# Mixture-of-experts phase: 64 slots a tile, fp32 products in TensorE's column halves, sums kept in PSUM

**Profile.** The page is one execution under the profiler, slowest core; times in us unless marked ns, Lnnn a source line. Parts: engine busy times, 40 slices in busy tenths (PEclk is TensorE's granted clock), DMA queues, the critical chain, the costliest instruction groups (busy, mean ns, idle before and its releaser), DMA issues. The chain is left out here.

```text
span 4128.8 us, 68727 instructions
## 1 busy us (share of the span) xinstructions
PE 3319.5 (80%) x24243; PEld 1925.2 (47%) x24544; DVE 2791.7 (68%) x3813; ACT 2102.0 (51%) x2591; POOL 413.7 (10%) x162
## 2 busy tenths in 40 slices
PE   0477989898989898999436878778698697988887
PEld 0464656565656565655222433434343344444443
DVE  8927787878797978785371667667241334288988
ACT  5416676767676767674322454555201023165655
POOL 0000000000000000000001133243100000033332
PEclk9968999999999999999667878888899898999999
DMA  3414040404040403130205434345512201186765
GB/s 129 145 80 154 24 132 16 145 7 142 7 141 15 132 26 121 42 105 23 94 18 181 149 116 142 119 128 152 203 41 94 95 1 64 61 326 249 258 244 213
DMA packets 140362, 468.22 MB, mean 113 GB/s; under 512 B 15563, under 2 KB 36555, under 8 KB 134507
## 3 DMA queue, kind: packets, MB, share of 16 engines
q1 hardware_dynamic: 138862, 461.83, 33.4%
q0 software_dynamic: 1344, 4.26, 0.4%
HBM read 426.13 MB, written 19.99 MB: 108 GB/s over the span
## 5 line engine op out<-in xcount | busy, mean ns | idle before, releaser
L705 DVE TENSOR_TENSOR xh_prob_low<-xh_prob 128x1024 bf16<-128x1024 f32 x512 | 625.7, 1226 | 178.1 <-ACT xh_prob L599 178.1
L599 ACT ACTIVATE xh_prob<-xh_ps 128x1024 f32<-128x1024 f32 x512 | 522.9, 1024 | 272.8 <-PE xh_ps L505 260.9
L502 PE MATMUL xh_ps<-xh_v_parts,xh_prob 128*128 (+1 forms) x4096 | 422.0, 220 | 0.3 <-DVE xh_prob_low L705 0.3
L505 PE MATMUL xh_ps<-xh_v_parts,xh_prob_low 128*128 (+1 forms) x4096 | 409.0, 192 | 0.0
L492 PE MATMUL xh_ps<-xh_q_low_max,xh_k_high_one 128*128 128x512 bf16 x1024 | 389.0, 380 | 18.3 <-ACT xh_q_low_max L592 12.0
L502 PEld LDWEIGHTS xh_ps<-xh_v_parts,xh_prob 128*128 128x128 bf16 x4096 | 367.9, 97 | 57.9 <-DVE xh_prob_low L705 0.4
L574 ACT CAST xh_prob<-xh_ps 128x1024 bf16<-128x1024 f32 x384 | 375.8, 1014 | 27.1 <-PE xh_ps L481 22.3
L505 PEld LDWEIGHTS xh_ps<-xh_v_parts,xh_prob_low 128*128 128x128 bf16 x4096 | 362.1, 98 | 57.5
L1509 PE MATMUL tk_ps<-tk_keys,tk_qs 65*128 65x512 f32 x512 | 287.3, 708 | 113.7 <-ACT tk_scores L1566 94.8
L490 PE MATMUL xh_ps<-xh_q_high,xh_k_parts 128*128 128x512 bf16 x896 | 340.6, 380 | 4.1 <-ACT xh_prob L599 4.1
L444 PE MATMUL xh_ps<-xh_ctx,x_wk 128*128 128x512 bf16 x1033 | 251.5, 388 | 62.9 <-DVE xh_k_parts L651 49.5
(11 more groups left out here) (465 smaller groups left out, 5372.7 us busy)
## 6 DMA issues: line engine op xcount, KB each, us to landing
xh_ctx<-ctx_parts SPq DMA_DIRECT2D x132, 768.0 KB, 4.3
tk_ctx<-ctxN SPq DMA_DIRECT2D x80, 768.0 KB, 4.2
moe_wg<-E_rg SPq DMA_DIRECT2D x22, 2048.0 KB, 7.9
moe_wu<-E_ru SPq DMA_DIRECT2D x22, 2048.0 KB, 7.9
moe_wd<-E_rd SPq DMA_DIRECT2D x22, 2048.0 KB, 8.3
tk_keys<-topk_keys SPq DMA_DIRECT2D x66, 520.0 KB
xh_k_high_one<-xh_k_parts SPq DMA_DIRECT2D x256, 64.0 KB, 2.0
ssm_context<-ctxT SPq DMA_DIRECT2D x16, 768.0 KB, 5.5
```

Source lines behind the costliest of these rows:

```text
L502: pe.matmul(ps[:, b, at:at + 2 * XE + 1], phigh[u][:, h, t * P:(t + 1) * P], vv[:, gt, h, 0:2 * XE + 1], start=(first and at == 0), stop=F ...
L505: ins = pe.matmul(ps[:, b, at + XE:at + 2 * XE + 1], plow[u][:, h, t * P:(t + 1) * P], vv[:, gt, h, XE:2 * XE + 1], start=False, stop=last ...
L599: act.activation(prob[u][:, :, :], ps[:, 2 + 2 * (u % 2):4 + 2 * (u % 2), :], ACT.Exp, scale=XSCALE).then_inc(p_ready, 1)
L705: dve.tensor_tensor(plow[u][:, :, :], prob[u][:, :, :], phigh[u], ALU.subtract).then_inc(p_low, 1)
```

**Old kernel.**

| what | before |
|---|---|
| time, median of 3 runs | 4121.19 us (4117.82 to 4132.44) |
| profiled execution, its own time | 4130.45 us |
| profiled execution, span | 4128.8 us |
| TensorE busy over the span | 3319.5 us (80%) |
| VectorE, ScalarE, GpSimd busy | 2791.7, 2102.0, 413.7 us |
| expert loop's gate weight loads | 22 |
| 60 us from 3840 us: TensorE, VectorE, ScalarE, GpSimd busy | 51.70, 53.21, 37.76, 22.39 us |
| same 60 us: granted TensorE clock, DMA rate | 0.91, 256 GB/s |
| highest DMA rate in a slice of 16 us of the expert phase | 405 GB/s |
| shared expert, 3526 to 3600 us: TensorE busy | 72.59 of 74.00 us |

**Task.**

```python
def _L1_ffn_ref(hidden_states, gate_w, shared_gate_w, ..., routed_down_w):
    ...
    g = _grouped_mm(sorted_x, routed_gate_w, tokens_per_expert)
    u = _grouped_mm(sorted_x, routed_up_w, tokens_per_expert)
    d = _grouped_mm(jax.nn.silu(g) * u, routed_down_w, tokens_per_expert)
    inv = jnp.argsort(order)
    routed_out = d[inv]
    return (shared_out + routed_out).reshape(b, s, h)
x = x + _L1_ffn_ref(_layernorm(x, axis=-1), L1_ffn_gate_w, ...)
```

**Modification.** A tile has 64 slots. The weights stay fp32 and go into the products as they are loaded, from three sets of buffers; the splitting into bf16 parts is gone, and with it all work of GpSimd in this phase. Each product with 64 stationary columns is issued in pairs, one into PSUM partitions 0 to 63 and one into 64 to 127. The shared expert's sum stays in PSUM banks 0 to 3 and all tiles add to it there; X is read once, at the end. The plan (counting, ranking) is interleaved with the shared expert's products. The loop runs in turns of three tiles, with the number of turns rounded up.

```diff
+SLOTS = 64
+SETS = 3
-        wp = [ph.sb("wg_parts", [P, 2, DC, FE], BF16), ph.sb("wu_parts", [P, 2, DC, FE], BF16),
-              ph.sb("wd_parts", [P, 2, FCE, D], BF16)]
+        aT = ph.sb("aT", [P, FCE, T])
...
+            with sp.Fori(1, rounds) as i:
+                for u in range(SETS):
+                    e = expert(bass.ds(SETS * i + u, 1))
+                    for m, used in enumerate((s["up_g_done"], s["up_u_done"], s["down_done"])):
+                        sp.wait_ge(used, SETS * i + u - SETS + 1)
                         load(e, u, m)
...
+            pe.wait_ge(s["shared_loaded"], 48)
+            shared_up(0)
             pe.wait_ge(s["hot_ready"], 1)
...
+            shared_up(1)
+            pe.wait_ge(s["count_out"], 1)
...
-                for a in range(2):
-                    for c in range(DC):
+                for c in range(DC):
+                    for a in range(2):
                         for t in range(NT):
-                            ins = pe.matmul(ps[:, 4 + a, c * P:(c + 1) * P], xsp[:, a, t, c * P:(c + 1) * P],
-                                            sel[:, t, :], start=(t == 0), stop=(t == NT - 1))
+                            ins = pe.matmul(ps[:, X_BANK, c * SLOTS:(c + 1) * SLOTS], xsp[:, a, t, c * P:(c + 1) * P],
+                                            sel[:, t, :], start=(a + t == 0), stop=(a == 1 and t == NT - 1))
...
-                for half in range(2):
-                    for c in range(DC):
-                        for a, w in TERMS:
-                            ins = pe.matmul(ps[:, 2 * m + half, :], xep[:, a, c, :],
-                                            wp[m][:, w, c, half * 512:(half + 1) * 512],
-                                            start=(c == 0 and a + w == 0), stop=(c == DC - 1 and a == 1))
+                pe.wait_ge(w_loaded[m][u], 16 * i + 16)
+                for c in range(DC):
+                    for k in range(2):
+                        ins = pe.matmul(ps[HALF[k], G_BANK + m, :], xe[:, c, :],
+                                        whole[u][m][:, c, k * 512:(k + 1) * 512],
+                                        start=(c == 0), stop=(c == DC - 1), skip_group_check=True)
...
                     for a in range(2):
-                        ins = pe.matmul(ps[:, 4 + t, :], selT[:, t * P:(t + 1) * P], dp[:, a, :],
-                                        start=(a == 0), stop=(a == 1))
+                        ins = pe.matmul(ps[:, OUT_BANK + t, :], selT[:, t * P:(t + 1) * P], dp[:, a, :],
+                                        start=False, stop=last and a == 1, skip_group_check=True)
...
-                    pe.wait_ge(s["spread_added"], j + 1)
                     gather(j + 1)
+                    pe.wait_ge(s["h_ready"], j + 1)
+                    for k in range(FCE // 2):
+                        ins = pe.transpose(ps[:, G_BANK + k // 2, k % 2 * P:(k % 2 + 1) * P], hh[:, k * P:(k + 1) * P], ident[:, :])
+                        if k % 2:
+                            ins.then_inc(s["hT_done"], 1)
...
+                    for c in range(FCE // 2):
+                        if c % 2 == 0:
+                            pe.wait_ge(hT_ready[c // 2], j + 1)
+                        for k in range(2):
+                            ins = pe.matmul(ps[HALF[k], DOWN_BANK, :], hT[:, c, HALF[k]],
+                                            whole[u][2][:, k * (FCE // 2) + c, :],
+                                            start=(c == 0), stop=(c == FCE // 2 - 1), skip_group_check=True)
...
-            link(dve.tensor_scalar(turns[:, :], startb[0:1, NE:NE + 1], 0.5, 0.25, ALU.mult, ALU.add))
+            link(dve.tensor_scalar(turns[:, :], startb[0:1, NE:NE + 1], 1.0 / SETS, 1.0 / SETS, ALU.mult, ALU.add))
...
-            add_spread(2 * n2)
+            dve.wait_ge(s["spread"], SETS * rounds + 1)
+            dve.tensor_tensor(X[:, :, :], ps[:, OUT_BANK:OUT_BANK + NT, :], X[:, :, :], ALU.add)
-        @block.gpsimd
-        def _(pool):
...
```

More of the change, by code:

```diff
@@ L2312, in experts @@
             "hot_ready", "count_done", "count_out", "start_done", "plan_ready", "expert_done", "table_ready",
[L2313 to L2321, removed]
+            "g_done", "g_silu", "a_ready", "shared_done", "rank_done", "slots_ready", "slots_done", "slots_read",
+            "sel_ready", "selT_ready", "gathered", "xe_ready", "up_g_done", "up_u_done", "silu_ready", "h_ready",
+            "hT_done", "down_done", "down_high", "down_low", "spread", "chain")}
+        hT_ready = [ph.sem(f"hT_ready{k}") for k in range(2)]
+        w_loaded = [[ph.sem(f"{m}{u}_loaded") for u in range(SETS)] for m in ("gate", "up", "down")]
         sources = ("E_rg", "E_ru", "E_rd")
-        def halves(m, half):
-            n = (DC, DC, FCE)[m] // 2
-            return slice(half * n, (half + 1) * n)
+        OUT_BANK, X_BANK, G_BANK, U_BANK, DOWN_BANK = 0, 4, 5, 6, 7
+        HALF = [slice(0, SLOTS), slice(SLOTS, 2 * SLOTS)]
         block = ph.ctx.enter_context(nc.Block())
@@ L2351, in load @@
                              ).then_inc(w_loaded[m][u], 16)
[L2353 to L2366, removed]
+            for u in range(SETS):
+                e = expert(slice(u, u + 1))
+                for m in range(3):
+                    if u == SETS - 1:
+                        if m == 0:
+                            sp.wait_ge(s["g_done"], FCE)
+                        if m == 2:
+                            sp.wait_ge(s["shared_done"], 1)
+                    load(e, u, m)
+            with sp.Fori(1, rounds) as i:
+                for u in range(SETS):
+                    e = expert(bass.ds(SETS * i + u, 1))
+                    for m, used in enumerate((s["up_g_done"], s["up_u_done"], s["down_done"])):
+                        sp.wait_ge(used, SETS * i + u - SETS + 1)
                         load(e, u, m)
             for m in range(3):
-                for u in range(2):
-                    sp.wait_ge(w_loaded[m][u], 16 * n2 + 16)
+                for u in range(SETS):
+                    sp.wait_ge(w_loaded[m][u], 16 * rounds)
             sp.nop().then_inc(ph.sem("sp_hold"), 1)
@@ L2383, in _, with shared_up @@
             ins.then_inc(s["logit_done"], 1)
+            shared = whole[SETS - 1]
+            def shared_up(n):
+                b = 2 * (n % 2)
+                if n >= 2:
+                    pe.wait_ge(s["a_ready"], n - 1)
+                for m in range(2):
+                    for c in range(DC):
+                        ins = pe.matmul(ps[:, b + m, :], shared[m][:, c, n * P:(n + 1) * P], YT[:, c, :],
+                                        start=(c == 0), stop=(c == DC - 1))
+                ins.then_inc(s["g_done"], 1)
+            pe.wait_ge(s["shared_loaded"], 48)
+            shared_up(0)
             pe.wait_ge(s["hot_ready"], 1)
@@ L2388, in _ @@
             ins.then_inc(s["count_done"], 1)
+            shared_up(1)
+            pe.wait_ge(s["count_out"], 1)
+            pe.matmul(ps[:, 7, 0:NE + 1], ntile[:, :], total_of[:, :], start=True, stop=True).then_inc(s["start_done"], 1)
+            pe.matmul(ps[0:NE, 5, 0:P], total_of[:, 0:NE], ntile[:, :], start=True, stop=True).then_inc(s["start_done"], 1)
             for t in range(NT):
@@ L2393, in _ @@
             ins.then_inc(s["rank_done"], 1)
[L2395 to L2397 removed]
+            shared_up(2)
             pe.wait_ge(s["count_out"], 2)
             pe.matmul(ps[0:1, 4, 0:MAXT + 2], ones[0:NE, 0:1], reach[:, :], start=True, stop=True).then_inc(s["expert_done"], 1)
+            shared_up(3)
             pe.wait_ge(s["slots_ready"], 1)
@@ L2405, in _ @@
             ins.then_inc(s["slots_done"], 1)
[L2407 to L2412, removed]
-                    for c in range(DC):
-                        ins = pe.matmul(ps[:, b + k, :], w[1][:, c, n * P:(n + 1) * P], YT[:, c, :],
-                                        start=(c == 0), stop=(c == DC - 1))
-                ins.then_inc(s["g_done"], 1)
+            for n in range(4, FCE):
+                shared_up(n)
             pe.wait_ge(s["a_ready"], FCE)
@@ L2419, in _ @@
                 for c in range(FCE):
-                    ins = pe.matmul(ps[:, t, :], aT[:, c, t * P:(t + 1) * P], wd[1][:, c, :],
+                    ins = pe.matmul(ps[:, OUT_BANK + t, :], aT[:, c, t * P:(t + 1) * P], shared[2][:, c, :],
                                     start=(c == 0), stop=(c == FCE - 1))
@@ L2457, in _ @@
             gather(0)
[L2459 to L2462, removed]
+            with pe.Fori(0, rounds) as i:
+                for u in range(SETS):
+                    j = SETS * i + u
                     pe.wait_ge(s["xe_ready"], j + 1)
-                    up(j, 0, s["up_g_done"])
+                    up(i, u, 0, s["up_g_done"])
                     spread(j)
-                    up(j, 1, s["up_u_done"])
-                    pe.wait_ge(s["spread_added"], j + 1)
+                    up(i, u, 1, s["up_u_done"])
@@ L2482, in _ @@
```

(124 more changed lines are left out.)

58 lines of the change are left out of this document (21 added, 37 removed).

**Estimate beforehand.** TensorE was taken to bound the expert loop: 24 tiles of 19.5 us make 468 us, 35 less, and hiding the plan saves about 15, so 50 less gives 4070 us. Predicted 4065 us, range 4000 to 4125.

**After the run.** New time over old: 0.9595, so faster.

| what | before | after |
|---|---|---|
| time, median of 4 runs | 4125.41 us | 3955.69 us (3948.95 to 3964.8) |
| ratio of after to before, 95% interval | | 0.9595 (0.9577 to 0.9612) |
| profiled execution, its own time; span | 4130.45; 4128.8 us | 3954.9; 3953.2 us |
| expert phase: first transposes to first routed gate product | 122.2 us | 110.0 us |
| loop of tiles: first gate product to the last spread | 502.7 us | 347.1 us |

The kernel is 170 us faster, 4.1%. Of the 175.6 us between the two spans 155.6 lie in the loop, 12.2 ahead of it and 1.0 behind it. The other 6.8 us lie in phases that the change doesn't touch; executions differ there by as much.

The account below looks back on a forecast made before the run.

Parts of the forecast that it names:

- TensorE bounds the loop, and goes on bounding it: Expert loop before: TensorE, busy 52 of 60 us, sets the time; after the change DMA still stays behind it.
- An fp32 record in column halves at 269 ns: Gate, up and down products: alternating halves overlap short of twofold, 269 ns a record; 48 records a tile take 12.9 us.
- Gather and spread stay at 2.0 us each: Each tile of the expert loop: gather and spread stay near the 2.0 us each taken from before.
- Transposes, copy and start of the down product at 2.5 us: Each tile, ahead of the down product: four fp32 transposes, the copy of their result and the product's start, estimated 2.5 us.
- A tile at 19.5 us: Expert loop: products, gather, spread, transposes and copy give 19.5 us a tile, against 25.2 us before.
- 24 tiles: Expert loop: uneven routing makes 20 tiles of 128 slots into 22 to 24 of 64, rounded to 24.
- DMA stays behind TensorE, but not far: Weight loads in the loop: 6.29 MB a tile take 15.6 us at 405 GB/s, less than TensorE's tile.
- The plan among shared work, 15 us: Ahead of the loop: the plan inside the shared work hides about 15 of 26 us.
- The strongest way to the other side, 4275 us without overlap: Products in the loop: halves do not overlap, a tile takes 28.1 us, 24 tiles 674 us; slower had chance 0.09.
- Sums kept in PSUM: Expert loop: the change takes away the wait for the add to X, which does not bound any more.

Follow-up runs that it names:

- run 4: Not a label: "the former run", then "4 of 20 down products". That run: kernel before, splits cut to 32 columns from the second tile on; 4110.47 us, ratio 0.9953.

**Why the prediction had the right sign and too small a gain.**

The forecast was 4065 us, in a range of 4000 to 4125; measured were 3956 us, 170 less than before where about 60 had been forecast. The step that failed is the time of one tile, put at 19.5 us where 14.38 were measured: the sum had the right terms, and three of them were too large. The main cause of the outcome: the fp32 products of the expert loop run in pairs in TensorE's two column halves at fully twice the rate. With the halves of each product run one after the other, and a small full-width product between them, the kernel took 4197.5 us, more than the 4128 of the kernel before beside it; its loop took 588.6 us against 347.1 with the change whole, of which about 34 us are the small products themselves. The overlap alone doesn't make the gain: of the 156 us by which the loop got shorter, 76 lie in the gate, up and down products, which without overlap would have been slower than before (an estimated 262 + 248 = 510 us against 337), and 84 in gather and the exchange of h (split, transposes, copies), which went from 130.8 to 46.7 us. The 84 are read from the two traces; no run took that part of the change alone. With nearly all splitting of weights cut from the kernel before, its gather and exchange took 106.1 us, so about 25 of the 84 come with the splits.

- **TensorE bounds the loop, and goes on bounding it.** Right. It is busy 328 of 340 us after. VectorE was as full as TensorE before, but did not bound: with the splits cut to 32 columns the kernel before took only 21 us less.
- **An fp32 record in column halves at 269 ns.** The overlap was forecast, its size was not: this is a mis-sized term. It was taken from an earlier attention stage with 32 records of 512 columns in 8.6 us. That stage issues short bursts of 16 records, four each of 512, 384, 256 and 128 columns, and the 269 ns are the mean of the four widest alone, with the start of the burst in it. A burst as a whole took 2.38 us; at 0.43 us for a pair of 512 columns its columns make 2.2 us, so the halves overlapped almost fully there too. In long alternating runs a record takes 228 ns of busy time, and 16 take 3.4 to 3.65 us. A tile's three products take 10.9 us of busy time instead of 12.9: 2.0 us of the miss. The Trainium skill's page TensorEngine Tiling (Array Packing), section Theoretical Speedup, allows up to 2x for a dimension of at most 64, and its section Key Properties says that different tiles load weights and multiply in parallel; the trace agrees, with two records per 0.43 us.
- **Gather and spread stay at 2.0 us each.** Mis-sized. A gather with 64 moving columns takes 27.7/25 = 1.1 us. A spread takes 1.8 us with a short gap ahead of it, and took 1.7 before: the 39.2 us that gave 2.0 belonged to 21 spreads and not to 20. Together that is about 1.1 us of the miss.
- **Transposes, copy and start of the down product at 2.5 us.** Mis-sized, and taken from no row; before, it was 4.3 us from the end of gather to the down product. After, it is 0.84 us. With 64 slots and both halves side by side h is one piece of 128x512, and VectorE makes it in 0.7 us while TensorE gathers the next tile; four fp32 transposes and a copy of each two remain, in place of two rounds of split, transpose and copy. That is 1.7 us of the miss.
- **A tile at 19.5 us.** It is 14.38: 5.1 us less, and for 24 tiles 123 us, more than the whole miss of 109.
- **24 tiles.** Right: each of the three products has 384 records, 16 a tile.
- **The clock.** The forecast did not speak of it. Before, it fell in or behind most exchanges of h, and 14 of 20 down products ran below the full clock, 23 us longer in all than at the full one. After, TensorE pauses for about 0.3 us ahead of a down product, and the clock stays at the full 2.4 GHz. This gain stands in the down products and comes on top of the shorter exchange.
- **DMA stays behind TensorE, but not far.** This meant that the 15.6 us of a tile's loads fit into TensorE's 19.5. The 15.6 were right, 15.7 at the 400 GB/s measured, but the order turned round with the tile at 14.38 us: TensorE asks for 6.29 MB / 14.38 us = 437 GB/s, more than DMA delivers. In the loop TensorE never waited for a load all the same, as the loop lives on the sets loaded ahead: with two sets in place of three it waited for gate weights in 11 of 24 tiles, and the loop took 13 us more.
- **The plan among shared work, 15 us.** 12.2 us lie ahead of the loop. With the plan moved back ahead of the shared expert that stretch grew by 7 us in one trace, and the kernel's time by about 5.
- **The strongest way to the other side, 4275 us without overlap.** With the halves of each product run apart it came out at 4197.5 us, about 34 of them for the small products that kept them apart, and with about 40 us of overlap left between a tile's down product and the next gate product. With the loop's 588.6 us less 34 and plus 40 it would be 595 where 674 had been said, mainly as gather and exchange were put too high there too. So the forecast's bet on overlap was the one that decided the sign.
- **Sums kept in PSUM.** The wait for the add had been called one that does not bound. With an add to X after every tile the loop after took 346.8 us against 347.1.

**What to carry to other kernels.**

Where a product has at most 64 stationary columns, write it as two independent products into the two partition halves of PSUM and issue them in alternation: here the overlap was worth an estimated 248 us in a loop of 347 (241.5 us by the loop with the halves apart, less 34 for the small products there, and 40 for the overlap that they left), and without it the rewrite would have been slower than what it replaced. The order matters, not just the placement: half after half gave back 88 us. Look also at what stands between the products: the shorter way from gather to the down product gave as much of the loop's gain (84 us) as the products did (76). Read the rate of such a pair from a long run of alternating records, divided by wall time, and check next whether DMA can still feed the faster loop.

**What the runs showed of the hardware.**

- Column halves overlap over a short reach only. With the halves one after the other, the second began beside the fourth record from the end of the first, so 4 of its 8 records overlapped (5.4 us a product, where alternation took 3.65); with a full-width product between them none did. Two different products overlap in the same way: in the latter run the gate product began in one half beside the last four records of the down product in the other.
- From a half-width to a full-width product and back there is a short drain. In the run with the halves kept apart an up product took 7.5 us from its start to the gather's, where 16 x 0.43 + 0.33 us for the small product make 7.2: 0.3 us for two changes of width. The page TensorEngine Tiling (Array Packing) of the Trainium skill, section Key Properties, says that a change of tiling mode drains the engine; the trace agrees.
- While GpSimd split weights, VectorE's smallest instruction took over twenty times as long. Subtracting a constant from 128x4 elements, before (GpSimd busy with a split from 3869.53 to 3877.73 us) and after (GpSimd idle):

```profile
3869.78 3.93 DVE L2598 TENSOR_SCALAR moe_small<-moe_small 128x4 f32<-128x4 f32 x1
```

```profile
3771.36 0.17 DVE L2571 TENSOR_SCALAR moe_small<-moe_small 128x4 f32<-128x4 f32 x1
```

  The page Advanced Engine Details and Errata of the Trainium skill, section Mode Summary, says that VectorE's second port into SBUF is shared with GpSimd, and that GpSimd's instructions and those of VectorE in a two-port mode block each other; the trace agrees. In the kernel before with nearly all splitting cut, GpSimd's too, this instruction took 0.17 us in all 21 places. That run was only 21 us faster in all.
- A pause of TensorE can cost its own length and then the clock. In the kernel before, with the splits all but gone, the first 3.3 us of a down product ran at a granted clock of 0.54 after an exchange in which TensorE was busy for 1.2 of 3.2 us; in the kernel after TensorE was busy for 1.65 of the 1.9 us in the same place, and the clock stayed at 1.00. It doesn't come each time: in the former run 4 of 20 down products took 5.34 us, at the full clock, behind the same exchange. The page TensorE: Matmul & The Clock Gate, section Part 1: The HAM clock gate, of the Trainium skill says that the throttled clock is the default and that activity lifts it; the trace agrees.
